# A gated cross-attention and soft-MoE kernel: VectorE's steps of the heads shifted by one unit, and the filler matmuls taken out

## What was changed

The order of the calls in the heads' loops is changed on four engines. On TensorE the scores of the next unit go ahead of the first half of the arguments, `state` and `factor` stand together in a batch's first unit, and of the filler one matmul call is left in each of the first two units. On VectorE `post_b`, `lstats` and `lnorm` come one unit or more later, `qf` follows `kv`, and the reciprocal of `mu` stands ahead of the loop, with the multiplication by `scale` folded into `unit_mu` behind it. On GpSimd `residual` waits for the scores of its batch. On ScalarE the first decay stands ahead of a wait, `softplus(1)` in the loop. The arguments of unit 1 have banks of their own, and the arguments contract over 64 rows instead of 15. Not shown are the bank numbers handed through, the wider tiles `MROW` and `GROW`, and a few moved semaphore waits.

```diff
...
     EPC = P // S
-    RB = 32
+    RB = P // 2
     NS = 3
     KR = NS + NS * HPC
+    KA = RB
...
             return XN[:, b] if b < 6 else XNQ[:, b - 6]
+        ROWT = [(5, 0), (0, DC * P)]
+        def arg_bank(v, half):
+            return {(0, 1): 6, (1, 1): 5}.get((v, half), 4)
+        def rec_bank(b, c):
+            return 4 if (b, c) == (NB - 1, NC - 1) else 5
...
             def norm(b):
                 pool.wait_ge(ss_sb, NC * (b + 1))
                 pool.tensor_scalar(SS[:, b, 1], SS[:, b, 0], NORM_FLOOR_SQ, 0.0, ALU.max, ALU.add).then_inc(rn_step, 1)
-                pool.wait_ge(rn_step, 2 * b + 1)
-                pool.tensor_tensor(SS[:, b, 2], SS[:, b, 1], neghalf[:, 0:NC], ALU.pow).then_inc(rn_step, 1)
-                pool.wait_ge(rn_step, 2 * b + 2)
-                pool.tensor_tensor(SS[:, b, 3], SS[:, b, 2], SCL[:].to_broadcast([P, NC]), ALU.mult).then_inc(rn_sb, 1)
+                pool.wait_ge(rn_step, b + 1)
+                pool.tensor_tensor(SS[:, b, 3], SS[:, b, 1], neghalf[:, 0:NC], ALU.pow).then_inc(rn_sb, 1)
             def lnrs(b):
...
             for b in range(NB):
+                pool.wait_ge(s_ps, NC * b + NC)
+                residual(b)
                 if b >= 2:
                     head_rs(b - 2)
-                residual(b)
+                if b + 2 < NB:
+                    ev(b + 2)
+                if b >= 3:
+                    lnrs(b - 3)
                 if b >= 4:
                     norm(b - 4)
-                if b >= 2:
-                    lnrs(b - 2)
-                if b + 2 < NB:
-                    ev(b + 2)
             head_rs(NB - 2)
+            lnrs(NB - 3)
             norm(NB - 4)
+            head_rs(NB - 1)
             lnrs(NB - 2)
             norm(NB - 3)
-            head_rs(NB - 1)
+            lnrs(NB - 1)
             norm(NB - 2)
-            lnrs(NB - 1)
...
                     act.copy(SIN[k][:, :, b, :], PS[:, 5, k * ES:(k + 1) * ES].rearrange("p (e s) -> p e s", e=E)).then_inc(slot_sb, 1)
+            decay(0, 0)
...
             for k in range(2):
                 act.dma_start(GROW[NS:KR, k, :], GHL[HPC * k:HPC * k + HPC, 0]).then_inc(rows_in[0], 16)
-            decay(0, 0)
             decay(0, 1)
-            softplus(1)
...
             for v in range(NT):
...
                 if v + 2 < NT:
                     decay(v + 2, 1)
-                if c == 0 and b >= 3:
-                    sqn(b - 3)
+                if v == 0:
+                    softplus(1)
+                if c == 0 and b >= 4:
+                    sqn(b - 4)
             for k in range(NB + 5):
-                if k <= 1:
-                    heads(NB - 1, k)
                 if 3 <= k <= NB + 2:
                     edt(k - 3)
                 if 2 <= k <= NB + 1:
                     ecb(k - 2)
                 if k < NB:
                     xnt(k)
+                if k == 0:
+                    heads(NB - 1, 0)
+                    heads(NB - 1, 1)
                 if 5 <= k:
                     slot(k - 5)
                 if 1 <= k <= NB:
                     lsb(k - 1)
                 if k == 1:
+                    sqn(NB - 4)
+                if k == 2:
                     sqn(NB - 3)
-                if k == 3:
+                if k == 4:
                     sqn(NB - 2)
                 if k == 5:
...
                 if (c == 0 and half == 0) or k == 2:
                     pe.wait_ge(rows_in[b % 2], 16 * (NS + 2) * (b // 2 + 1))
-                pe.wait_ge(dec_sb, k)
-                pe.matmul(PS[:, 4, :].rearrange("p (j i) -> p j i", j=HPC), identb[:],
+                if k == 3:
+                    pe.wait_ge(rowsT_sb, 2)
+                else:
+                    pe.wait_ge(dec_sb, 1 if k == 2 else k)
+                bank = arg_bank(v, half)
+                pe.matmul(PS[:, bank, :].rearrange("p (j i) -> p j i", j=HPC), identb[:],
                           late[:].unsqueeze(1).to_broadcast([P, HPC, P]), start=True, stop=False)
-                pe.matmul(PS[:, 4, :].rearrange("p (j i) -> p j i", j=HPC), GROW[r0:r0 + KR, half, c * P:(c + 1) * P],
-                          MROW[r0:r0 + KR, HPC * half:HPC * half + HPC, c * P:(c + 1) * P],
+                pe.matmul(PS[:, bank, :].rearrange("p (j i) -> p j i", j=HPC), GROW[r0:r0 + KA, half, c * P:(c + 1) * P],
+                          MROW[r0:r0 + KA, HPC * half:HPC * half + HPC, c * P:(c + 1) * P],
                           start=False, stop=True).then_inc(arg_ps, 1)
             def args_direct(half):
...
                 else:
                     pe.wait_ge(c_sb, v)
+                if v == 6:
+                    pe.wait_ge(rowsT_sb, 4)
                 for hh in range(DC):
                     for r in range(HPC):
...
             def state(b):
                 pe.wait_ge(ek_sb, b + 1)
+                if b >= 1:
+                    pe.wait_ge(kv_sb, b)
                 if b == 0:
...
             def factor(b):
-                if b >= 1:
-                    pe.wait_ge(kv_sb, b + 1)
                 g, n = b // GB, H * (b % GB)
                 for hh in range(2):
...
                 if c == 0 and b >= 1:
                     pe.wait_ge(hts_sb, 2 * b)
+                if b == 0 and c == 0:
+                    pe.wait_ge(dec_sb, 2)
                 if c == 1:
                     pe.wait_ge(kv_sb, b + 1)
                     pe.wait_ge(qf_sb, b + 1)
+                def carried(hh):
+                    return pe.matmul(PS[:, 6, (2 + hh) * P:(3 + hh) * P], KVS[:, b % 2, hh, :], QF[:, b % 2, hh, :],
+                                     start=(hh == 1), stop=(hh == 0))
                 for hh in range(2):
-                    if c == 1:
-                        mm = pe.matmul(PS[:, 6, (2 + hh) * P:(3 + hh) * P], KVS[:, b % 2, hh, :], QF[:, b % 2, hh, :],
-                                       start=True, stop=False)
-                        if hh == 1:
-                            mm.then_inc(ho_ps, 1)
+                    if hh == 1 and c == 1:
+                        carried(0)
+                        carried(1).then_inc(ho_ps, 1)
                     for r in range(HPC):
                         mm = pe.matmul(PS[HD * r:HD * r + HD, 6, (2 * c + hh) * P:(2 * c + hh + 1) * P],
                                        VE[:, NC * b + c, HPC * hh + r, :], DEC[b % 2][:, c, 2 * r + hh, :],
-                                       start=(c == 0), stop=True)
+                                       start=(c == 0 or hh == 0), stop=(c == 0 or hh == 1))
                 mm.then_inc(hd_ps, 1)
             def recon(b, c):
                 pe.wait_ge(hts_sb, 2 * b + 2)
                 if b == 0 and c == 0:
                     pe.wait_ge(rec_ones, 7)
-                if NC * b + c >= 1:
+                bank = rec_bank(b, c)
+                if bank == 4:
+                    pe.wait_ge(dec_sb, 4 * NB)
+                elif NC * b + c >= 1:
                     pe.wait_ge(hb_sb, NC * b + c)
                 if b == 0 and c == 0:
-                    pe.wait_ge(rowsT_sb, 2)
-                if b == 2 and c == 0:
-                    pe.wait_ge(rowsT_sb, 4)
-                if c == 0:
-                    warm(1)
+                    pe.wait_ge(dec_sb, 4)
...
             factor(0)
-            pe.wait_ge(rowsT_sb, 2)
-            warm(1)
             args(1, 0)
-            warm(1)
             args(1, 1)
             for v in range(NT):
                 b, c = divmod(v, NC)
+                if v + 1 < NT:
+                    scores(v + 1)
+                if v == 4:
+                    rows_transposes(1)
+                if v == 0:
+                    pv(b, c)
                 if v + 2 < NT:
                     args(v + 2, 0)
-                if v + 1 < NT:
-                    scores(v + 1)
-                pv(b, c)
+                if v:
+                    pv(b, c)
                 if b >= 1:
                     recon(b - 1, c)
                 if v + 2 < NT:
                     args(v + 2, 1)
-                if b + 1 < NB:
-                    if c == 0:
-                        state(b + 1)
-                    else:
-                        factor(b + 1)
+                if b + 1 < NB and c == 0:
+                    state(b + 1)
+                    factor(b + 1)
                 if v < 2:
-                    warm(1)
-                if v == 5:
-                    rows_transposes(1)
+                    pe.wait_ge(dec_sb, 4)
+                    warm(1, 5)
             for k in range(NB + 5):
-                if k <= 1:
-                    recon(NB - 1, k)
                 if 4 <= k <= NB + 3:
                     p_edT(k - 4)
                 if 3 <= k <= NB + 2:
                     p_ecT(k - 3)
                 if k < NB:
                     p_xnT(k)
+                if k == 0:
+                    recon(NB - 1, 0)
+                    recon(NB - 1, 1)
                 if 5 <= k:
                     p_slot(k - 5)
                 if 1 <= k <= NB:
...
```

(111 more changed lines are left out.)

## What the kernel has to compute

```python
# attention: q = layernorm(x), k = v = ctx, 8 heads of 32
itilde, ftilde = gate_in @ Wi_w.T + Wi_b, gate_in @ Wf_w.T + Wf_b
csum   = cumsum(log_sigmoid(ftilde))
Dtilde = where(tril, csum_i - csum_j, -inf) + itilde_j
max_d  = max_j(Dtilde)
C      = (q @ k.T) * exp(Dtilde - max_d) / TAU
Htilde = C @ v / (max(abs(sum_j C), exp(-max_d)) + 1e-6)
x      = x + groupnorm_per_head(Htilde) * gn_w + gn_b
# soft mixture of experts
xn     = layernorm(layernorm(x)) * ln_gamma + ln_beta
logits = (unit(xn) * scale) @ unit(mu)
slot_in = dispatch.T @ xn            # dispatch: softmax over tokens
slot_out = gelu(slot_in @ w1 + b1) @ w2 + b2
x      = x + combine @ slot_out      # combine: softmax over slots
```

## Baseline

| what | before |
| --- | --- |
| time, median of 2 runs | 217.22 us |
| the profiled execution's own time | 213.21 us |
| its span in the trace | 211.5 us |
| TensorE busy (matmuls) | 185.7 us, 88% |
| VectorE busy | 144.7 us, 68% |
| ScalarE busy | 101.1 us, 48% |
| GpSimd busy | 86.1 us, 41% |
| chain that ended last: TensorE, VectorE, ScalarE | 55%, 27%, 7% of the span |
| of the chain, the filler's line 744 | 5% |
| mean granted clock of TensorE | 0.984 of full speed |

### Profiler output for the unedited kernel

The page is one execution under the profiler, slowest core; times in us unless marked ns, Lnnn a source line. Parts: engine busy times, 40 slices in busy tenths (PEclk is TensorE's granted clock), DMA queues, the critical chain, the costliest instruction groups (busy, mean ns, idle before and its releaser), DMA issues.

```text
span 211.5 us, 4171 instructions
## 1 busy us (share of the span) xinstructions
PE 185.7 (88%) x1499; PEld 131.6 (62%) x1499; DVE 144.7 (68%) x377; ACT 101.1 (48%) x242; POOL 86.1 (41%) x123
## 2 busy tenths in 40 slices
PE   0569999998999969999999989968999997799993
PEld 0455666654566646666666668856998975666662
DVE  3499999833577596869696975999766680254543
ACT  6239468193436240636454354794787753600000
POOL 5367788671001617477859596582020000000000
PEclk9999999999999996999999999988999999999999
DMA  4996595000011000000000000000000000002322
GB/s 123 292 353 149 134 203 102 2 7 8 1 21 34 12 4 2 3 5 0 8 0 3 0 0 5 2 0 0 0 3 0 0 5 0 3 0 99 104 99 99
DMA packets 14182, 9.96 MB, mean 47 GB/s; under 512 B 5561, under 2 KB 14145, under 8 KB 14161
## 3 DMA queue, kind: packets, MB, share of 16 engines
q1 hardware_dynamic: 14128, 9.68, 17.6%
q10 hardware_dynamic: 32, 0.01, 0.0%
HBM read 7.39 MB, written 2.10 MB: 45 GB/s over the span
## 4 chain that ended last, share of the span: by engine, by line
PE 55%; DVE 27%; ACT 7%; issue 4%; DMA 2%; SPq 2%; ACTq 1%; DVEq 0%
PE PS L984 7%; PE PS L744 5%; PE PS L890 5%; PE PS L799 4%; PE PS L843 4%; PE PS L722 4%; PE PS L972 4%; PE PS L720 3%; PE PS L756 3%; PE PS L817 3%; DVE Q L1036 3%; ACT D L537 3%; DVE VM L1013 2%; PE PS L794 2%; DMA X<-in_x 2%
## 5 line engine op out<-in xcount | busy, mean ns | idle before, releaser
L447 POOL TENSOR_TENSOR SM<-SM,neghalf 128x16 f32<-128x16 f32 x8 | 24.5, 3060 | 24.2 <-DVE SM L1167 24.2
L554 ACT COPY HB<-PS 128x272 f32<-128x272 f32 x16 | 6.2, 389 | 23.0 <-PE PS L820 23.0
L843 PE MATMUL PS<-MU,QKT 128*128 128x256 f32 x64 | 16.1, 396 | 0.6 <-ACT QKT L581 0.6
L686 PE MATMUL PS<-QKT,WZ 128*64 128x256 f32 x64 | 16.1, 399 | 0.0
L493 ACT COPY QKT<-PS 128x512 f32<-128x512 f32 x16 | 8.8, 587 | 14.7 <-PE PS L676 14.7
L984 PE MATMUL PS<-QKT,VE 128*128 128x256 f32 x64 | 15.7, 390 | 0.0
L756 PE MATMUL PS<-QKT 32*128 32x128 f32 x256 | 13.4, 300 | 2.1 <-DVE C L1145 2.1
L744 PE MATMUL PS<-QKT,ident 128*128 128x512 f32 x24 | 13.9, 664 | 0.6 <-ACT HB L554 0.6
L1145 DVE TENSOR_TENSOR D<-PS,D 128x1024 f32<-128x1024 f32 x8 | 9.8, 1219 | 6.7 <-PE PS L756 6.7
L984 PEld LDWEIGHTS PS<-QKT,VE 128*128 128x128 f32 x64 | 11.6, 189 | 4.2 <-issue 2.5
L720 PE MATMUL PS<-late,identb 128*128 128x512 bf16 x30 | 11.4, 380 | 3.1 <-ACT D L537 2.1
(11 more groups left out here) (183 smaller groups left out, 475.0 us busy)
## 6 DMA issues: line engine op xcount, KB each, us to landing
X<-in_x SPq DMA_DIRECT2D x8, 256.0 KB, 4.8
C<-in_ctx SPq DMA_DIRECT2D x16, 128.0 KB, 4.4
W<-in_L_ffn_w SPq DMA_DIRECT2D x4, 512.0 KB, 8.7
out<-QKT SPq DMA_DIRECT2D x8, 256.0 KB, 2.1
MROW<-MHL SPq DMA_DIRECT2D x24, 4.0 KB
MU<-in_L_ffn_mu SPq DMA_DIRECT2D x1, 256.0 KB, 4.4
B2R<-in_L_ffn_b SPq DMA_DIRECT2D x16, 16.0 KB, 1.7
GROW<-GHL SPq DMA_DIRECT2D x14, 6.0 KB
```

Source lines behind the costliest of these rows:

```text
L447: pool.tensor_tensor(SM[:, u, 4], SM[:, u, 3], neghalf[:], ALU.pow).then_inc(gn_rs, 1)
L686: mm = pe.matmul(PS[0:2 * GH, 2 + g, 0:SEQ], WZ[:, k, w:w + 2 * GH], QKT[:, NC * b:NC * b + NC, k, :], start=(b % GB == 0 and k == 0), sto ...
L843: mm = pe.matmul(PS[:, 1, c * ES:(c + 1) * ES], XNT[:, b % 2, k, c * P:(c + 1) * P], MU[:, k], start=(k == 0), stop=(k == DC - 1))
```

## On the chip

Run time went down by 6.0%.

The changed kernel takes 202.0 us, the median of 11 runs (200.41 to 207.05), beside 216.6 us for the kernel before in 10 runs on the same chip. The ratio is 0.9397, 95% interval 0.9339 to 0.9456; it leaves out the executions that lie over 1.5% above the fastest of their own kernel, in which the granted clock was lower. The profiled execution took 202.07 us, with a span of 200.3 us.

What follows compares the result with a forecast made beforehand. The prediction took TensorE to bind the steady loop, then three engines almost alike. Its terms, 8 + 3 + 2 - 1.5 = 11.5 us, were taken as 11 for engines waiting on each other: 206 us, range 201 to 213.

Steps and rivals of the forecast that it cites:

- 8 us from seven batches without filler: Steady heads loop: a batch falls by 1.2 us to 8.6 us, giving 8 us over seven batches.
- TensorE binds in the steady loop, and the filler stands on its path for about 1.1 us a batch: Steady heads loop: TensorE is busy 9.44 of 9.82 us per batch, about 1.1 us of it filler ahead of the reconstruction.
- Without filler three engines are almost alike, TensorE near 8.3 us, and a batch takes 8.6: Steady heads loop after the change: TensorE near 8.3 us, VectorE 7.7, GpSimd 7.6, little slack; a batch takes 8.6 us.
- The 64-row arguments cost nothing: Argument matmuls in the heads: over 64 rows they keep their 512 columns and cost nothing.
- The scores ahead of the argument keep the wait for a decay away from them: Heads loop on TensorE: with scores ahead of the first argument half, the decay wait no longer precedes them; no separate size.
- 3 us earlier at the loop's start: Ahead of the loop: with its own banks and the scores first, unit 1 starts 3 us earlier than 49.84 us.
- 2 us from the reciprocal and the low clock behind it: Third batch: moving the 1.67 us reciprocal ahead removes most of the stall behind which the clock was 0.86; 2 us gained.
- VectorE gets 3.5 us more work behind the loop, and 1.5 us are lost there: Behind the loop: one batch's statistics and normalisation add 3.5 us, earlier transposes return 2.25 us; about 1.5 us lost.
- On the other side, the clock falls to 1.2 GHz without filler: Heads loop: clock falls to 1.2 GHz for three batches, each 14 us instead of 8.6, giving 222 us; slower 0.10.

## Afterwards

### Why the forecast came out, and which of its steps did not

The forecast was 206 us, 201 to 213; measured were 202.0 us, a ratio of 0.94. The main cause of the gain in the steady loop is the filler that is gone: put back into the changed kernel, it lengthens a steady batch from 8.85 to 9.71 us and the kernel from 200.4 to 206.8 us. That is 6.4 us, about half of what was gained. The other half comes from the rest of the change: with the filler put back, the kernel is still 3.45% faster than before. And the rest of the change is what lets the filler go: in the old order the kernel without filler took 220, 223, 235 and 237 us, so that even its two faster executions are 3.35% slower than before.

That the sum came so near is partly luck, as its misses cancel. It had 8 us from seven batches without filler, 3 from the loop's start, 2 from the reciprocal and the low clock behind it, and 1.5 lost behind the loop. The two profiled executions, 213.21 and 202.07 us, differ by 9.7 us up to the last scores and by 1.5 more behind them. Of the 9.7 us about 0.9 are the start's and 3.1 the reciprocal's, which leaves 5.7 us for the six batches that lost a filler; and behind the loop 1.5 us were gained, not lost.

The steps, one by one:

- *TensorE binds in the steady loop, and the filler stands on its path for about 1.1 us a batch.* Right, but the size was 0.86 us, in the new order (9.71 against 8.85 us) as in the old (9.82 against 8.95 us at full clock).
- *Without filler three engines are almost alike, TensorE near 8.3 us, and a batch takes 8.6.* It took 8.85, with TensorE busy in 8.73, VectorE in 7.69 and GpSimd in 7.14: TensorE alone binds. TensorE's sum was under-sized by 0.4 us, and a batch fell by 0.97 us instead of 1.2.
- *The 64-row arguments cost nothing.* Wrong in the old order, where they cost 0.43 us a batch (9.38 against 8.95): over 15 rows the argument matmul and the scores behind it start together, over 64 rows the scores start 0.32 us later. In the new order they showed no cost: at the same mean clock of 0.999 the kernel took 200.59 and 200.79 us on 15 rows, 200.41 and 200.47 on 64. There only one argument matmul of a steady batch has 32-row matmuls right behind it, where the old order had three; whether that is the whole reason was not tried.
- *The scores ahead of the argument keep the wait for a decay away from them.* Right: with the argument put ahead again a batch takes 9.72 us, with a wait of 0.78 us. This move goes with another: before, the factor's matmuls stood between the two argument halves and filled most of that wait (0.33 us of it was left); the change takes them away to the batch's first unit. Together the moves give the steady batch hardly more than the filler does: 8.95 us without filler in the old order on 15 rows, 9.38 on 64 rows, and 8.85 in the changed kernel, on 64 rows.
- *3 us earlier at the loop's start.* The first scores there start 2.7 us earlier, but the batch behind them grew from 8.25 to 10.0 us, so that one batch on only 0.9 us of the 2.7 are left. TensorE waits in that batch once, 0.69 us for a decay; the rest of the growth is its busy time, 9.32 us against 8.25. An argument half that stood ahead of these scores now stands behind them: this work was moved, not saved. Softplus with its two table loads, 1.28 us each, also moved from ahead of the loop into this batch, but behind that wait, and TensorE waits for nothing there. The Trainium skill, in the page "ScalarE: Activation LUTs", section "What ACT_TABLE_LOAD costs", puts such a load at 1283 ns; the trace agrees. The 1380 ns of drain that the page adds for a switch do not show here: the next activation starts 0.02 us behind the load. The rows of the changed kernel, TensorE's wait and then a table load with its next activation:

```profile
49.77 0.39 PE L739 MATMUL PS<-late,identb 128*128 128x512 bf16 x1 [0.69 <-ACT C L548]
...
51.57 1.28 ACT L524 ACT_TABLE_LOAD   x1
52.87 0.51 ACT L524 ACTIVATE JNK<-JNK,ones 32x256 f32<-32x256 f32 x1
```

- *2 us from the reciprocal and the low clock behind it.* The mechanism was right, the term too small: the two batches took 11.48 and 11.22 us, 3.1 us more than two steady ones of 9.82, and about 8.85 each after. The reciprocal moved alone brought both to 9.8 us, but only 0.74% of the kernel's time.
- *VectorE gets 3.5 us more work behind the loop, and 1.5 us are lost there.* This is the step that missed in sign: from the last scores to the first slot matmuls the time fell from 28.5 to 27.0 us. The work was over-sized: VectorE's busy time in it went from 24.0 to 24.4 us only. One batch's statistics did slide in (eight instructions for them instead of six), but the last `qf` of 0.41 us went out, and a normalisation that took 1.75 us before now takes about 0.7. The wait of 2.25 us ahead of the first row maximum is gone, as forecast.
- *On the other side, the clock falls to 1.2 GHz without filler.* In the profiled execution of the changed kernel it did not fall in the heads, and the mean clock of none of its executions was under 0.957. In the old order it did fall: without filler and on 15 rows, in the profiled execution of 237 us, the clock went down in a wait of 1.65 us for VectorE and stayed at 0.50 for 71 us; the four executions took 220 to 237 us, and with 64 rows 215 to 243 us. Before the change the same wait was there, and with filler the clock was back within a batch. The changed kernel has no such wait in its heads. Whether the reciprocal's move alone, which takes that wait away, would have let the filler go in the old order was not tried.

What stays open is how much of the safety is due to the 64 rows. With 15 rows in the new order the clock fell in three of six executions (246 to 251 us), and in none of 19 with 64 rows to a mean below 0.952; but in the old order 64 rows did not hold it up, and the profiled fall on 15 rows stood behind a wait of 1.05 us for a transfer, a wait of at most 0.30 us in the profiled executions on 64.

### What to carry to other kernels

A filler on the queue of the engine that binds costs most of its time in every round, here 0.86 of 1.13 us, but it may also be what brings the clock back after a stall: look in the trace at what the clock does around the longest wait, and take that wait away in the same change as the filler. When moves on one queue fill each other's gaps, price them together: with the factor's matmuls moved away but the argument left ahead of the scores, a batch took 9.72 us, and with both moves 8.85. And time several executions where a clock can fall: the changed kernel on 15-row arguments took 200.6 us in one execution and 250.5 in another.

### What the runs showed of the hardware

In the old order without filler, the granted clock stayed at 0.50, 1.2 GHz, for 71 us in which TensorE was shown busy in 70.27 us: a high busy share in the trace stood beside the low clock throughout. In the changed kernel with 15-row arguments a steady batch took 15.1 us at that level; the changed kernel's own took 8.85 us at full clock.

In the changed kernel's heads and softmaxes the clock falls once: TensorE waited 2.4 us for VectorE, the mean clock was 0.55 from 128 to 130 us, 0.50 from 130 to 134 us, and 1.00 again from 136 us on.

```profile
engine line waited for: us in total, times, longest us
...
PE PS L901 <- DVE QKT L1264: 2.4, 1, 2.4
```

Matmuls over few rows can share the array: an argument matmul over 15 rows started at 58.76 us and the first three of the 32-row scores behind it at 58.77 to 58.78 us, with 64 rows at 117.70 and 118.02 us. The Trainium skill says in the page "TensorE: Matmul & The Clock Gate", section "Part 3: Packing small matmuls — row/col tiling", that matmuls on different groups of 32 rows run concurrently; the 15-row pair agrees with it. Different rows alone were not enough here: an argument matmul on the upper 64 rows did not overlap the scores behind it either, though the first of these use the lower rows.

```profile
69.73 0.39 PE L723 MATMUL PS<-MROW,GROW 64*128 64x512 bf16 x1
70.05 0.73 PE L757 MATMUL PS<-QKT 32*128 32x128 f32 x16
```
